# The last pair of a Strassen-Winograd kernel: products in another order, another PSUM bank for two of them, and a store in quarters

**Profile.** One profiled execution on the slowest core, in us unless ns is written; L12 is line 12 of the kernel. 1 busy time (PEld: TensorE's weight loads), 2 busy tenths in 40 slices (PEclk: granted clock), 3 DMA queues, 4 the chain that ended last, 5 costly groups with the idle time before them and its releaser, 6 DMA issues.

```text
span 960.9 us, 17804 instructions
## 1 busy us (share of the span) xinstructions
PE 951.2 (99%) x5765; PEld 878.3 (91%) x5765; DVE 743.2 (77%) x1641; ACT 236.9 (25%) x541; POOL 294.4 (31%) x228
## 2 busy tenths in 40 slices
PE   8999999999999999999999999999999999999997
PEld 6998999999999999999999999999999999999996
DVE  5877877877777877778777778777778777788774
ACT  5444212222222222222222122222122222222210
POOL 3002333133332133332233331333321333322331
PEclk9999999999999999999999999999999999999999
DMA  8666234333334332344242343332343323443311
GB/s 350 184 200 181 72 115 139 112 113 104 103 115 136 108 116 91 103 128 129 96 130 76 115 136 113 111 108 99 115 136 110 113 96 107 119 135 93 132 46 44
DMA packets 46694, 116.04 MB, mean 121 GB/s; under 512 B 20433, under 2 KB 20561, under 8 KB 45521
## 3 DMA queue, kind: packets, MB, share of 16 engines
q1 hardware_dynamic: 45824, 111.54, 35.2%
q0 software_dynamic: 576, 4.19, 2.1%
q10 hardware_dynamic: 272, 0.03, 0.0%
HBM read 77.97 MB, written 33.59 MB: 116 GB/s over the span
## 4 chain that ended last, share of the span: by engine, by line
PE 98%; DVE 1%; ACT 0%; issue 0%; POOL 0%; POOLq 0%; DVEq 0%; ACTq 0%
PE pc L499 17%; PE pa L510 13%; PE pb L510 13%; PE y_ps L471 12%; PE pb L513 9%; PE pa L513 9%; PE pd L499 9%; PE pd L554 4%; PE pc L554 4%; PE pc L536 1%; PE pd L536 1%; PE pa L524 1%; PE pb L524 1%; PE pd L544 1%; PE pa L527 1%; PE pb L527 1%
## 5 line engine op out<-in xcount | busy, mean ns | idle before, releaser
L471 PE MATMUL y_ps<-mix_w,x_sb 128*128 128x128 f32 x1024 | 193.9, 274 | 0.0
L394 POOL TENSOR_TENSOR out_sb<-out_sb,u 128x512 f32<-128x512 f32 x90 | 127.8, 1450 | 202.2 <-DVE u L1109 202.2
L471 PEld LDWEIGHTS y_ps<-mix_w,x_sb 128*128 128x128 f32 x1024 | 167.9, 190 | 12.3 <-issue 0.5
L364 POOL TENSOR_TENSOR ya<-ya 128x512 f32<-128x512 f32 x30 | 39.9, 1331 | 380.0 <-DVE ya L1014 380.0
L1014 DVE TENSOR_TENSOR ya<-y_ps,bias_sb 128x512 f32<-128x512 f32 x128 | 87.8, 687 | 37.5 <-PE y_ps L471 33.8
L499 PE MATMUL pc<-w_hi,s_hi 128*128 128x512 f32 x240 | 99.1, 413 | 0.0
L510 PE MATMUL pa<-w_hi,a_hi 128*128 128x376 f32 x240 | 94.6, 394 | 0.7 <-ACT p L825 0.7
L499 PE MATMUL pc<-w_hi,s_lo 128*128 128x512 f32 x240 | 94.4, 393 | 0.0
L499 PE MATMUL pc<-w_lo,s_hi 128*128 128x512 f32 x240 | 93.8, 391 | 0.0
L817 ACT ACTIVATE mid_hi<-pd 128x128 fp32r<-128x128 f32 x62 | 17.2, 278 | 273.2 <-PE pd L544 273.2
L810 ACT ACTIVATE exps<-logits,neg_max 128x8 f32<-128x8 f32 x64 | 19.3, 301 | 264.5 <-DVE neg_max L1031 264.5
(11 more groups left out here) (214 smaller groups left out, 2553.7 us busy)
## 6 DMA issues: line engine op xcount, KB each, us to landing
x_sb<-in_x SPq DMA_DIRECT2D x64, 512.0 KB, 3.8
out_sb<-in_x SPq DMA_DIRECT2D x64, 512.0 KB, 4.4
out<-out_sb SPq DMA_DIRECT2D x64, 512.0 KB, 2.8
w_raw<-in_base_t SPq DMA_DIRECT2D x5, 1024.0 KB, 11.3
w_raw<-neg POOLq DMA_DIRECT2D x4, 1024.0 KB, 10.4
bias_sb<-bias_rows SPq DMA_DIRECT2D x62, 64.0 KB, 4.8
w_raw<-in_side SPq DMA_DIRECT2D x1, 544.0 KB, 6.8
lb_raw<-in_lora_b SPq DMA_DIRECT2D x1, 512.0 KB, 14.1
```

The source lines that it names most:

```text
L364: nc.gpsimd.tensor_tensor(y_block(0, 1), y_block(0, 1), y_block(0, 0), ALU.subtract).then_inc(s3_set, 1)
L394: nc.gpsimd.tensor_tensor(o, o, u2[:, :], ALU.add).then_inc(done, 1)
L471: mm = nc.tensor.matmul(y_ps[q % 2][:, j * P:(j + 1) * P], x_sb[m][:, c * P:(c + 1) * P], mix_w[m][:, :], start=True, stop=True)
```

**Timings so far.**

| | us |
|---|---|
| median of 3 runs | 962.78 (962.57 to 963.47) |
| profiled execution, its own time | 962.68 |
| its span in the profile | 960.9 |
| PE (TensorE) busy | 951.2 (99%) |
| DVE (VectorE) busy | 743.2 (77%) |
| POOL (GpSimd) busy | 294.4 (31%) |
| ACT (ScalarE) busy | 236.9 (25%) |

**Reference program.**

```python
h = gelu(cond @ W0 + b0); h = gelu(h @ W1 + b1)
att = softmax(h @ W2 + b2)                                  # 128 x 8
y = einsum('boi,bih->boh', einsum('bk,koi->boi', att, weight), x) + (att @ bias_k)[:, :, None]
base = einsum('bsd,od->bso', y, base_W)                     # 1024 x 1024
probs = softmax(einsum('bsd,ed->bse', y, router_W))         # 8 experts, top 2
w = top-2 of probs, divided by their sum, as a dense row of 8
mid = einsum('bsd,edr->bser', y, lora_A) * w[..., None]     # 8 x 16 = 128 columns
out = x + base + 2 * einsum('bser,erd->bsd', mid, lora_B)
```

**Patch.** For the last pair alone, a function `closing` for TensorE runs P4 ahead of P5, writes the even rows' `up` for out12 and P3 on top of it into `y_ps[1]`, transposes the odd rows' `mid` into `y_ps[0]` ahead of P5's last quarter, and runs the odd rows' `up` between the quarters of P3. P5, which was in `pc` together with P3, is alone there, and VectorE adds it to both out22 and out12. The output of the last pair is stored in four quarters, each when its last addition is done, in the order out11, out21, out22, out12.

```diff
--- before.py
+++ after.py
@@ -205,6 +205,7 @@
         up11_mm, up12_mm, up21_mm, up22_mm = (sem(f"up{n}_mm") for n in (11, 12, 21, 22))
         out11_p12, out11_up, out12_done = sem("out11_p12"), sem("out11_up"), sem("out12_done")
         out21_p74, out21_up = sem("out21_p74"), sem("out21_up")
+        out12_p5 = sem("out12_p5")
         out22_p7, out22_p5, out22_up = sem("out22_p7"), sem("out22_p5"), sem("out22_up")
 
         ROUTE = 12
@@ -327,10 +328,13 @@
                 sp.dma_start(out_rows[p, 1, :, :], out_sb[k][1][:, :]).then_inc(out_stored[k][1], 16)
 
             over_pairs(sp, lambda: None, lambda: body(1, 1), body)
-            store(NP - 1, 1)
+            for s, half, done in ((0, 0, out11_up), (1, 0, out21_up), (1, 1, out22_up), (0, 1, out12_done)):
+                cols = slice(half * BANK, (half + 1) * BANK)
+                sp.wait_ge(done, NP - 2)
+                sp.dma_start(out_rows[NP - 1, s, :, cols], out_sb[1][s][:, cols]).then_inc(out_stored[1][s], 16)
             for k in range(2):
                 for s in range(2):
-                    sp.wait_ge(out_stored[k][s], 16 * (NP // 2))
+                    sp.wait_ge(out_stored[k][s], 16 * (NP // 2) + 16 * k)
 
         @block.gpsimd
         def _(pool):
@@ -637,6 +641,43 @@
                 plain_up_base(0, pb)
                 up(1, pd, False, plain_up)
 
+            def closing(p):
+
+                wait_operand(A22, p)
+                pe.wait_ge(out22_p7, p - 1)
+                for j in range(HALF):
+                    mm = product_with_side(A22, T4, pb, j, 1, False)
+                    if j == HALF - 1:
+                        mm.then_inc(p4_mm, 1)
+                    if j == 2:
+                        pe.wait_ge(u2_ready, p - 1)
+                        transpose_mid(2 * p)
+                wait_mid(2 * p)
+                up(0, pd, True, up11_mm)
+                pe.wait_ge(y_ready, 4 * NP)
+                up(1, y_ps[1], True, up12_mm)
+                wait_operand(S1, p)
+                pe.wait_ge(out22_up, p - 2)
+                for j in range(HALF):
+                    mm = product(S1, T1, pc, j, True)
+                    if j == HALF - 1:
+                        mm.then_inc(p5_mm, 1)
+                    if j == 2:
+                        transpose_mid(2 * p + 1, y_ps[0])
+                wait_operand(S4, p)
+                for j in range(HALF):
+                    mm = product(S4, B22, y_ps[1], j, False)
+                    if j == HALF - 1:
+                        mm.then_inc(p3_mm, 1)
+                    if j == 1:
+                        wait_mid(2 * p + 1)
+                        pe.wait_ge(out11_up, p - 1)
+                        up(0, pd, True, up21_mm)
+                    if j == 2:
+                        pe.wait_ge(out22_p5, p - 1)
+                        pe.wait_ge(out12_p5, 1)
+                        up(1, pc, True, up22_mm)
+
             def body(p, k):
                 def mixed_in(q, j):
 
@@ -700,6 +741,10 @@
                         mm.then_inc(p6_mm, 1)
                     mixed_in(3, j)
 
+                if last(p):
+                    closing(p)
+                    return
+
                 wait_operand(S1, p)
                 if not opening(p):
                     pe.wait_ge(out22_up, p - 2)
@@ -730,12 +775,6 @@
                 up(1, pc, False, up12_mm)
 
             over_pairs(pe, lambda: plain_pair(0), lambda: plain_pair(1), body)
-            pe.wait_ge(out11_up, NP - 2)
-            transpose_mid(2 * NP - 1)
-            wait_mid(2 * NP - 1)
-            up(0, pd, True, up21_mm)
-            pe.wait_ge(out12_done, NP - 2)
-            up(1, pc, True, up22_mm)
 
         @block.scalar
         def _(act):
@@ -918,7 +957,7 @@
                 exponents(2 * p + 1)
 
             over_pairs(act, first_pair, second_pair, body)
-            split_mid(2 * NP - 1, up12_mm, NP - 2)
+            split_mid(2 * NP - 1, up12_mm, NP - 2, y_ps[0])
 
         @block.vector
         def _(dve):
@@ -1216,6 +1255,24 @@
                     take_lo(T2, n)
                 plain_add(1, 1)
 
+            def closing(p, k):
+
+                add_side_b(p)
+                add_up11_p74(p, k)
+                split_mid(2 * p + 1, y_ps[0])
+                add_p5(p, k)
+                dve.wait_ge(u2_in12, p - 1)
+                add_into(k, 0, 1, pc[:, :], out12_p5)
+                dve.wait_ge(up21_mm, p - 1)
+                dve.wait_ge(out21_p74, p - 1)
+                add_into(k, 1, 0, pd[:, :], out21_up)
+                dve.wait_ge(up22_mm, p - 1)
+                dve.wait_ge(out22_p5, p - 1)
+                add_into(k, 1, 1, pc[:, :], out22_up)
+                dve.wait_ge(p3_mm, p - 1)
+                dve.wait_ge(out12_p5, 1)
+                add_into(k, 0, 1, y_ps[1][:, :], out12_done)
+
             def body(p, k):
                 mixing = not last(p)
                 mixes = mixes_after(p)
@@ -1262,14 +1319,14 @@
                 split_mid(2 * p)
                 if mixing:
                     split_low(A12, p + 1)
-                add_p5(p, k)
-                add_side_b(p)
-                add_up11_p74(p, k)
+                if last(p):
+                    closing(p, k)
+                else:
+                    add_p5(p, k)
+                    add_side_b(p)
+                    add_up11_p74(p, k)
 
             over_pairs(dve, first_pair, second_pair, body)
-            finish_out12(NP - 1, 1)
-            split_mid(2 * NP - 1)
-            finish_odd(NP - 1, 1)
 
     return nc
```

**Predicted.** The prediction took TensorE to bound the kernel up to its tail, where it runs out of work. It summed 962.78 - 1.1 (last addition earlier) - 0.6 (shorter last store), predicting 961.1 us, range 960.5 to 962.0.

**After the run.** The kernel needs nearly the same time, 0.15% less.

The kernel after takes 961.36 us (median of 20 runs, 960.64 to 962.10) against 962.77 us before (20 runs): a ratio of 0.9985, 95% interval 0.9979 to 0.9991, which is 1.4 us less. Its profiled execution has a span of 959.5 us where before it was 960.9, also 1.4.

What follows compares the result with a forecast made beforehand.

Steps and rivals of the forecast that it cites:

- TensorE's gap in the tail: Between the second transposition and its up-projection: nearly all of the 1.23 us, 0.96 of it counted as idle, goes.
- The reason given for the filling: In the tail: P4 moved ahead of P5 lets VectorE's routing of the second half start about 2.8 us earlier.
- the 1.23 us: TensorE, 954.16 to 955.39 us: time in which the high and low halves of the transposed block must be made.
- The term of 1.1 us: Last addition ends some 1.1 us earlier: nearly all of 1.23 gained, 0.1 given back at the first transposition.
- The cover for routing: Second half's routing, 2.94 us, is covered with 3.5 us by two up-projections (0.72 each) and three quarters of P5 (2.05).
- The store's term: Behind the last addition: 256 KB left instead of a half saves up to 0.65 us, estimated 0.55, summed as 0.6.
- The strongest way to slower: Kernel's end: last three stores complete one behind another, each at 3.1 us, giving 965.9 us; chance of slower 0.04.
- The extra addition: VectorE in the tail: one more addition of 0.69 us, but ahead of P3's end; last addition still follows TensorE's last product.

**Why the prediction was right, and which of its terms were off.**

The prediction was 961.1 us, within 960.5 to 962.0, as the sum of a last addition 1.1 us earlier and a last store 0.6 us shorter. Measured were 961.36 us, 1.4 us less than before, with 0.95 us from the first term and 0.51 from the second in the profiles. Both terms work as the prediction said, and both were set too large. Where it said why they would be as large as that, three steps missed: the condition for filling the gap, the time of the routing, and what the store in quarters does in the new order.

**Main cause: TensorE's gap in the tail is filled.** Before, the second transposition was TensorE's last work but for the two up-projections that need its result; ScalarE and VectorE made the high and low halves in between, and the next product came 1.23 us after the transposition's start. After, a quarter of P5 and half of P3 stand there, and no gap is left: the last product starts 12.08 us after the first one behind P6 instead of 13.04. That the filling does it, and not something else in the new order, is seen in a kernel with only a quarter of P3 there: 0.4 us of gap came back.

**The reason given for the filling was too narrow.** The prediction put the gain down to P4 standing ahead of P5, which lets routing start early. It does start 2.7 us earlier. But P4 was also put behind P5 again, with the second transposition ahead of P3's last quarter, the odd rows' up-projections behind P3, and the banks and the store in quarters kept. That kernel took 961.42 us, the same within its interval, and its tail was longer by only 0.2 us. More hangs on the bank: with the second transposition written to the bank from which VectorE still had to add the even rows' up-projection, TensorE stood 0.6 us longer and the kernel took 961.94 us. The prediction did not mention that condition.

**Not all of the 1.23 us was the hand-over.** The prediction read them as the time to make the two halves. The kernel before shows VectorE at another addition when ScalarE had the high half ready:

```profile
954.36 0.69 DVE L1074 TENSOR_TENSOR out_sb<-pc,out_sb 128x512 f32<-128x512 f32 x1
954.97 0.28 DVE L1069 TENSOR_TENSOR mid_lo<-pd,mid_hi 128x128 fp32r<-128x128 f32 x1
...
954.47 0.28 ACT L817 ACTIVATE mid_hi<-pd 128x128 fp32r<-128x128 f32 x1 [3.22 <-PE pd L544]
```

The high half ended at 954.75 and the low half began at 954.97; behind the first transposition of the same pair it began 0.03 us after the high half's end. So some 0.2 us of the gap were VectorE's order, and moving that addition behind the low half might have won them without any other change. No run tried it.

**The term of 1.1 us was too large by 0.15.** It had taken 0.1 off the gap of 1.23 for a first transposition placed closely; 0.27 came off. P4, from its first product to the up-projection behind it, took 3.71 us instead of 3.55. With the first transposition one quarter earlier it took 3.64: so 0.07 was the wait that had been foreseen, and 0.09 is the transposition's own slot, which the prediction put at nothing when it moved one into P4. P5, now with the second transposition in it instead of the first, took 2.96 us instead of 2.86. But for rounding, the 0.16 and the 0.10 make up the 0.27.

**The cover for routing had no slack.** The prediction set 2.94 us of routing against 3.5 us of products. Routing took 3.37, since it now ran beside GpSimd's last additions and a copy of 8 columns took 0.61 us instead of 0.17, ending at 948.45, just behind GpSimd's end at 948.42. With the logits made by an addition out of PSUM instead, P5 fell to 2.89 us and the last product came 0.10 us earlier. With the first transposition earlier and the copy kept, the 0.14 us won in P4 and in the up-projections behind it was waited away in front of the second. This step missed in size by 0.43 us, but since the cover was just long enough, only 0.07 to 0.10 of it reached the end: in the kernel after, the second transposition started 0.26 us behind the matmul ahead of it instead of 0.23. The prediction's own numbers left 0.56 us of slack, but not with a slower routing in mind; that it sufficed was luck.

**The store's term held in size, but not as a term of its own.** The prediction estimated 0.55 us from 256 KB fewer at the end; the span ended 2.63 us after the last addition instead of 3.14, 0.51 less. The store in quarters alone, in the old order, gave 0.65 us of tail (962.13 us). What the prediction did not see is that this new order needs the quarters. The last two additions are 0.70 us apart in both orders, but in the old one they belong to the same half of the output, and the other half was issued 2.72 us earlier. In the new one they belong to different halves, so with halves both stores came within 0.70 us, moved as one megabyte at about 400 GB/s, and took 3.87 us from the last addition to the end, 962.38 us in all. From the first product behind P6 to the end, the new order with halves gained 0.24 us (17.06 us against 17.30), the quarters alone 0.65, and the two together 1.46: more than their sum. The times say the same (0.4, 0.6 and 1.4 us), but the intervals of the first two take in no change at all. A new order that finishes one half early and stores in halves was not run. In the Trainium skill, "DMA: Bandwidth & Descriptors", section "Anatomy of one DMA", a DMA costs a fixed part of about 2.0 us and its bytes at 436 GB/s, stated for the path issued from GpSimd; an estimate by it is 2.6 us for a quarter and 3.2 for a half. The traces of these stores, issued from SyncE, show medians of 2.1 us for a quarter and of 2.6 (the last two of the kernel before) to 2.8 us (all its 64) for a half, from issue to landing. The difference of the two agrees, and the fixed part is smaller here.

**The strongest way to slower** was stores that complete one behind another at 3.1 us each. It did not come: the last two quarters moved in one stretch of 1.5 us, and the span ended 2.63 us after the last addition.

**The extra addition** of P5 (0.69 us) was rightly left out of the sum: VectorE waited 0.61 us behind it.

The interval of the measured gain is 0.9 to 2.0 us, so the times alone would not tell 1.4 from the predicted 1.7. The terms above are read from the profiles. In two kernels with the same products in the same order the last product started at the same place in the tail to 0.02 us, while over all the profiles the part ahead of the tail varied by 1.3 us. The runs without the copy and with the first transposition earlier are one profile each, and their differences of 0.1 us rest on that.

**What to carry to other kernels.**

When the end of a kernel hangs on a hand-over from TensorE through two other engines and back, put independent products into it, at least as many microseconds as the hand-over takes, and give what is handed over a bank that nobody still has to read. When the order of the last results changes, look at which of them share a store: here two that share none came last, both half stores became ready within 0.70 us, and without the smaller stores all but 0.24 us of the new order's gain of 0.96 was lost. When work of one engine moves to another place, cost it anew for what runs beside it there, and count the slots of small matmuls as well as the waits: this transposition took 0.09 us of P4, and in the kernel before P5 with one in it took 2.86 us where P3 with none took 2.74.

**What the runs showed of the hardware.**

Here a VectorE copy from SBUF to SBUF waited for a GpSimd addition that was under way, although it has only 8 columns. The kernel before shows it all along. Its copies of the logits, by source (min/median/max in ns):

```profile
...
L1028 DVE COPY logits<-pa x32: 155/167/168, 31.1 to 937.5; 128x8 f32<-128x8 f32 x32
L1028 DVE COPY logits<-side_b x30: 171/820/973, 109.4 to 950.5; 128x8 f32<-128x8 f32 x30
...
```

The same copy takes 167 ns out of PSUM and 820 ns (median) out of SBUF; the shortest of the latter, 171 ns, is the last pair's, where GpSimd was idle. In the pair before it the copy took 0.75 us and ended at 925.80, 0.03 us after the GpSimd addition beside it (924.48 + 1.29). The last pair's copy was drawn out to 0.61 us where it fell beside GpSimd's last addition, and ended 0.03 us after it: in the kernel after, with the store in halves, with the second transposition in the old bank, and with the first transposition earlier (0.60 us there). With P4 behind P5 again it came after GpSimd was done and took 0.17 us. When the copy was replaced by an addition out of PSUM, the comparison with both inputs in SBUF was drawn out in its place and ended 0.08 us after GpSimd, while the addition with one input in PSUM and the reduction took 0.16 us each beside GpSimd. This is what the Trainium skill says in "SBUF — State Buffer", section "Who interferes with whom": copies in a two-port mode, and operations with two SBUF inputs against a GpSimd instruction that reads SBUF, take the port pair shared with GpSimd, and whoever comes second is blocked for the whole instruction, while an operation with at most one SBUF input outside those modes is not. The runs here agree on the operation with two SBUF inputs and on those with at most one. The copy was held as the page says of one in a two-port mode; that it ran in such a mode, no row shows.
